# A cross attention with its context in six slices, its fold in halves and its first pieces moved ahead

## What was changed

The context is subtracted in six slices (three of 534, 534 and 533 columns for each of its two parts) and not in four of 800 or 801; it has a semaphore for each part, and each part is loaded as soon as its buffer is free. Context 1 is loaded during the mixture of experts, context 2 after the stacked keys and queries of batch 0, and the weights of the next stage after the keys of batch 1. The casts stand in pairs 0, 1, 3 and 4 of a batch (for the first in 2 to 5, as before). The fold is in two halves: the first four pairs in iteration 6 of the batch itself, the other four in iteration 2 of the next, and its result lies at the end of the two banks of the pieces. The queries stay in PSUM; four pieces of batch 0 go ahead of their multiplication. The first piece of a batch may start before the last one of the batch before it is evicted. The table of the exponent is loaded by a small instruction at the start.

```diff
             def _(sp):
-                load_context(sp, d, early, 0)
+                for b in range(2):
+                    for part in range(2):
+                        load_context(sp, d, early, b, part)
...
-NSPLIT = 4
+NSPLIT = 6
+THIRD = 534
...
+def load_context(sp, d, c, b, part):
+
+    if b > 0:
+        sp.wait_ge(c.split, 1 + (b - 1) * NSPLIT + 3 * (part + 1))
+        sp.wait_ge(c.cast, 1 + (b - 1) * 4 + 2 * (part + 1))
+    if part == 0:
+        sp.dma_start(c.stA[:, :], d["ctxT"][bass.ds(b, 1), 0:P].rearrange("o p c -> (o p) c")).then_inc(c.a_in, 16)
+    else:
+        for s in (0, 64):
+            sp.dma_start(c.stB[s:s + 64, :], d["ctxT"][bass.ds(b, 1), P:DC].rearrange("o p c -> (o p) c")).then_inc(c.b_in, 16)
+
...
+def context_arrived(eng, c, b, part):
+
+    if part == 0:
+        eng.wait_ge(c.a_in, (b + 1) * 16)
+    else:
+        eng.wait_ge(c.b_in, (b + 1) * 32)
...
-    return hi[:, 0:M], src[:, :]
 
 
...
-    pool.wait_ge(c.cast, 1 + b * 2 + n // 2 + 1)
+    part, third = n // 3, n % 3
+    hi, lo, src = ((o.ah, o.al, c.stA), (o.bh, o.bl, c.stB))[part]
+    s = slice(THIRD * third, min(THIRD * third + THIRD, M))
+    pool.wait_ge(c.cast, 1 + b * 4 + part * 2 + min(third + 1, 2))
     pool.tensor_tensor(lo[:, s], src[:, s], hi[:, s], ALU.subtract).then_inc(c.split, 1)
 
 
 def split_context(pool, c, b, o):
 
...
-        pool.tensor_copy(*high_context(pool, c, b, o, part)).then_inc(c.cast, 1)
+    for part, (hi, src) in enumerate(((o.ah, c.stA), (o.bh, c.stB))):
+        context_arrived(pool, c, b, part)
+        pool.tensor_copy(hi[:, 0:M], src[:, :]).then_inc(c.cast, 2)
     for n in range(NSPLIT):
         low_context(pool, c, b, o, n)
...
-        pF = pUF[:, 128:128 + KC * NQ].rearrange("p (n i) -> p n i", n=KC)
+        pF = [pK[:, 1 - n, BANK - NQ:BANK] for n in range(KC)]
...
-                        if p == PAIRS - 1 and not first and not last:
-                            next_context(b + 2)
+                        if p == 5 and not first and not last:
+                            load_context(sp, d, c0, b + 2, 0)
                         if j == 0:
...
-
-                def next_context(b):
-                    sp.wait_ge(split, 1 + b * NSPLIT)
-                    sp.wait_ge(cast, 1 + b * 2)
-                    load_context(sp, d, c0, b)
-
-                next_context(1)
+                    if not first and not last:
+                        load_context(sp, d, c0, b + 2, 1)
+
                 sp.dma_start(ks[SHIFT:P, :, :].rearrange("p a c -> p (a c)").bitcast(F32), d["x1_ones"]).then_inc(ones_in, 16)
+                stack_keys(0, True, False, range(0, 3))
                 sp.wait_ge(qcl_done, 2 * KC)
-                for j in range(4):
-                    stack_queries(j)
-                    stack_keys(0, True, False, range(j, j + 1))
-                next_context(2)
-                stack_keys(0, True, False, range(4, PAIRS))
-                load_weights(m, d, sp, "a1")
+                stack_queries(0)
+                stack_keys(0, True, False, range(3, 4))
+                stack_queries(1)
+                stack_keys(0, True, False, range(4, 6))
+                stack_queries(2)
+                stack_keys(0, True, False, range(6, PAIRS))
+                stack_queries(3)
+                for part in range(2):
+                    load_context(sp, d, c0, 2, part)
                 for b in range(1, B - 2):
                     stack_keys(b, False, False)
+                    if b == 1:
+                        load_weights(m, d, sp, "a1")
                 for b in (B - 2, B - 1):
                     stack_keys(b, False, True)
...
                         par = t // PAIRS
-                        if not last and 3 <= t % PAIRS < 3 + NSPLIT:
-                            low_context(pool, c0, b + par + 2, hl[par], t % PAIRS - 3)
+                        s = t % PAIRS - (2 if b + par == 0 else 1)
+                        if not last and 0 <= s < NSPLIT:
+                            low_context(pool, c0, b + par + 2, hl[par], s)
...
                     if i == 0:
                         pe.wait_ge(split, 1 + (b + 1) * NSPLIT)
-                        pe.wait_ge(cast, 1 + (b + 1) * 2)
-                    pe.wait_ge(kv_lo, 1 + b * NP + max(i - ahead, 0))
+                        pe.wait_ge(cast, 1 + (b + 1) * 4)
+                    if i in (6, 15) and b > 0:
+                        pe.wait_ge(f_done, 1 + (b - 1) * KC + (i == 15))
+                    pe.wait_ge(kv_lo, 1 + max(b * NP + i - ahead, 0))
...
                                 pe.wait_ge(kv_lo, 1 + (b + par + 1) * NP)
-                                pe.wait_ge(f_done, 1 + (b + par) * KC)
                         pe.wait_ge(low_done, 1 + (k0 + t) * 2 + part + 1)
...
-                    def fold_rows(par):
-
-                        pe.wait_ge(u_done, 1 + k0 + (par + 1) * PAIRS)
-                        for n in range(KC):
-                            for a in range(2):
-                                mm = pe.matmul(pF[:, n, :], u[:, par % 2, a, 4 * n:4 * n + 4, :].rearrange("p a c -> p (a c)"), fold,
-                                               start=(a == 0), stop=(a == 1))
+                    def fold_rows(par, n):
+
+                        pe.wait_ge(u_done, 1 + k0 + par * PAIRS + 4 * (n + 1))
+                        if b + par + n < B - 1:
+                            pe.wait_ge(kv_lo, 1 + (b + par + n + 1) * NP + (3 if n else 12))
+                        for a in range(2):
+                            mm = pe.matmul(pF[n], u[:, par % 2, a, 4 * n:4 * n + 4, :].rearrange("p a c -> p (a c)"), fold,
+                                           start=(a == 0), stop=(a == 1))
                         mm.then_inc(f_mm, 1)
...
-                        if least <= t - 3 and (t - 3) % PAIRS == PAIRS - 1:
-                            fold_rows((t - 3) // PAIRS)
                         valued = least <= t - 2 < T2
-                        first_pair = (t - 2) % PAIRS == 0
-                        if valued and not first_pair:
+                        if valued:
                             values(t - 2, 0)
                         if before:
                             turned_scores(t - 1, 0)
+                        if least <= t - 3 and (t - 3) % PAIRS == PAIRS - 1:
+                            fold_rows((t - 3) // PAIRS, 1)
                         beside_piece(t, 0)
-                        if valued and first_pair:
-                            values(t - 2, 0)
...
                         if valued:
                             values(t - 2, 1)
+                        if t % PAIRS == 6 and t < T2:
+                            fold_rows(t // PAIRS, 0)
                         beside_piece(t, 1)
...
+                for i in range(4):
+                    piece(0, 0, i, RING[i], 4)
                 for n in range(KC):
                     for c in range(KC):
                         mm = pe.matmul(pE[:, n, :], m.late["x1_wq"][:, c, P * n:P * n + P], m.xnT[:, c, :], start=(c == 0),
                                        stop=(c == KC - 1))
                     mm.then_inc(q_mm, 1)
-                for i in range(NP):
+                for i in range(4, NP):
                     piece(0, 0, i, RING[i % 5], 4)
                 pe.wait_ge(kv_lo, 1 + NP)
-                pe.wait_ge(q_done, KC)
+                pe.wait_ge(qcl_done, 2 * KC)
...
+                    def folded(par, n):
+
+                        act.wait_ge(f_mm, 1 + (b + par) * KC + n + 1)
+                        if b + par + n < B - 1:
+                            act.wait_ge(kv_mm, 1 + (b + par + n + 1) * NP + (5 if n else 14))
+                        act.activation(oT[:, n, bass.ds((b + par) * NQ, NQ)], pF[n], ACT.Identity,
+                                       bias=m.late["x1_bv"][:, n:n + 1]).then_inc(f_done, 1)
 
...
-                        if t - 3 >= least and (t - 3) % PAIRS == PAIRS - 1:
-                            par = (t - 3) // PAIRS
-                            act.wait_ge(f_mm, 1 + b + par + 1)
-                            for n in range(KC):
-                                act.activation(oT[:, n, bass.ds((b + par) * NQ, NQ)], pF[:, n, :], ACT.Identity,
-                                               bias=m.late["x1_bv"][:, n:n + 1]).then_inc(f_done, 1)
+                        if t % PAIRS == PAIRS - 1 and t < T2:
+                            folded(t // PAIRS, 0)
                         if t >= least + 1:
                             beside_piece(t - 1, 1)
-                        if not last and t % PAIRS in (2, 3, 4, 5):
-                            next_high(t // PAIRS, (t % PAIRS - 2) // 2, t % 2)
+                        casts = (2, 3, 4, 5) if b + t // PAIRS == 0 else (0, 1, 3, 4)
+                        if not last and t % PAIRS in casts:
+                            n = casts.index(t % PAIRS)
+                            next_high(t // PAIRS, n // 2, n % 2)
                         if before:
```

(82 more changed lines are left out.)

## What the kernel has to compute

```python
    def _L1_xattn_ref(x, y, Wq, bq, Wkv, bkv, Wo, bo):
        import jax, jax.numpy as jnp
        import numpy as np
        N_HEADS = 16
        b, l, d = x.shape
        m = y.shape[1]
        h = N_HEADS
        dh = d // h
        q = (jnp.einsum('bld,ed->ble', x, Wq) + bq).reshape(b, l, h, dh)
        kv = (jnp.einsum('bmc,ec->bme', y, Wkv) + bkv).reshape(b, m, h, 2 * dh)
        k, v = (kv[..., :dh], kv[..., dh:])
        scale = 1.0 / jnp.sqrt(jnp.asarray(dh, x.dtype))
        att = jax.nn.softmax(jnp.einsum('blhd,bmhd->blmh', q, k) * scale, axis=2)
        out = jnp.einsum('blmh,bmhd->blhd', att, v).reshape(b, l, d)
        return jnp.einsum('bld,ed->ble', out, Wo) + bo
    ...
    x = x + _L1_xattn_ref(_layernorm(x, axis=-1), ctx_768, L1_xattn_Wq, L1_xattn_bq, L1_xattn_Wkv, L1_xattn_bkv, L1_xattn_Wo, L1_xattn_bo)
```

## Baseline

| | |
|---|---|
| time, median of 3 runs | 1063.52 us (1063.03 to 1066.39) |
| the profiled execution, its time | 1063.65 us |
| its span | 1061.5 us |
| mean granted TensorE clock | 0.985 |
| PE busy | 977.0 us (92%) |
| PEld busy | 689.8 us |
| DVE busy | 644.7 us |
| ACT busy | 583.4 us |
| POOL busy | 648.5 us |

### Profiler output for the unedited kernel

How to read it: one execution, slowest core, us unless ns; L and a number is a source line. 1 busy time by engine, 2 the same in 40 slices (tenths; PEclk the granted TensorE clock), 3 DMA queues, 4 the chain that set the end, 5 groups by cost and what they waited for, 6 DMA issues and landing times. The chain is left out here.

```text
span 1061.5 us, 24969 instructions
## 1 busy us (share of the span) xinstructions
PE 977.0 (92%) x10077; PEld 689.8 (65%) x10077; DVE 644.7 (61%) x1408; ACT 583.4 (55%) x917; POOL 648.5 (61%) x368
## 2 busy tenths in 40 slices
PE   6779999999999999999998887899999999998987
PEld 2247777777777777777557554566666666776564
DVE  4635555555555555553576666677777787865676
ACT  4545555555555555553452525666776776642656
POOL 4247777777778686873131834679878878774000
PEclk9899999999999999999998999999999999999999
DMA  9169999989999999683500219644354352302000
GB/s 322 62 118 178 174 177 172 178 174 172 175 174 184 178 168 170 128 127 57 174 2 2 63 34 213 172 126 116 81 130 122 71 133 56 86 3 85 1 2 20
DMA packets 243841, 126.87 MB, mean 120 GB/s; under 512 B 223200, under 2 KB 224752, under 8 KB 242544
## 3 DMA queue, kind: packets, MB, share of 16 engines
q1 hardware_dynamic: 243728, 125.29, 56.2%
HBM read 48.94 MB, written 0.52 MB: 47 GB/s over the span
## 5 line engine op out<-in xcount | busy, mean ns | idle before, releaser
L433 POOL TENSOR_TENSOR pl<-prob,ph 128x1604 bf16<-128x1604 f32 x64 | 206.7, 3229 | 117.4 <-ACT ph L631 117.4
L1420 POOL TENSOR_TENSOR x_low<-x_prob 128x1024 bf16<-128x1024 f32 (+1 forms) x128 | 198.9, 1575 | 69.9 <-ACT x_prob L1620 66.4
L624 ACT ACTIVATE prob<-pS,nmax 128x1604 f32<-128x1604 f32 x64 | 102.3, 1598 | 200.7 <-DVE nmax L690 200.7
L526 PE MATMUL pU<-ctx_nh,pth 128*128 128x192 bf16 (+1 forms) x832 | 204.8, 246 | 0.0
L526 PE MATMUL pU<-ctx_nh,ptl 128*128 128x192 bf16 (+1 forms) x832 | 204.6, 246 | 0.0
L526 PE MATMUL pU<-ctx_nl,pth 128*128 128x192 bf16 (+1 forms) x832 | 204.5, 246 | 0.0
L498 PE MATMUL pS<-ctx_ah,quA 128*128 128x400 bf16 (+1 forms) x512 | 152.1, 338 | 9.5 <-ACT prob L624 6.1
L664 DVE TENSOR_REDUCE mx<-pS 128x1 f32<-128x802 f32 x128 | 127.2, 994 | 24.7 <-PE pS L506 13.4
L674 DVE TENSOR_SCALAR u<-pU,rinv 128x192 f32<-128x192 f32 x64 | 26.7, 418 | 145.8 <-PE pV L534 140.5
L631 ACT ACTIVATE ph<-prob 128x1604 bf16<-128x1604 f32 x64 | 98.6, 1540 | 5.9
L498 PEld LDWEIGHTS pS<-ctx_ah,quA 128*128 128x128 bf16 x512 | 50.3, 98 | 61.0 <-issue 23.2
(11 more groups left out here) (437 smaller groups left out, 2318.2 us busy)
## 6 DMA issues: line engine op xcount, KB each, us to landing
x_ks<-x_kh SPq DMA_DIRECT2D x128, 100.1 KB, 2.2
stN<-in_ctxn SPq DMA_DIRECT2D x24, 288.0 KB, 3.6
x_ks<-x_kl SPq DMA_DIRECT2D x64, 100.1 KB, 2.2
x_stA<-in_ctxT SPq DMA_DIRECT2D x8, 800.5 KB, 5.7
x_stB<-in_ctxT SPq DMA_DIRECT2D x16, 400.2 KB, 7.5
stA<-in_ctxT SPq DMA_DIRECT2D x8, 400.5 KB, 4.2
stA<-in_ctxT SPq DMA_DIRECT2D x8, 400.0 KB, 4.1
stN<-in_ctxn SPq DMA_DIRECT2D x8, 384.0 KB, 4.0
```

The lines of the kernel that those rows point to most:

```text
L433: pool.tensor_tensor(pl[:, k, 0:M0], prob[:, k, :], ph[:, k, 0:M0], ALU.subtract).then_inc(lo_done, 1)
L526: mm = pe.matmul(pU[:, 0:DC], pr[0:w, k, n, :], cx[0:w, n, :], start=(n == 0 and a == 0), stop=(n == MC - 1 and a == 2))
L624: act.activation(prob[:, k, :].rearrange("p (n c) -> p n c", n=4), banks[:, :, 0:KW], ACT.Exp, bias=nmax[:, k:k + 1], scale=SCALE, accum_o ...
L1420: pool.tensor_tensor(low[:, k, chunks, :], prob[:, k, chunks, :], high_bits(k, chunks), ALU.subtract).then_inc(low_done, 1)
```

## Forecast, written ahead of the run

TensorE was taken to bound the second cross attention, with idle time to recover; 14.4 us from six batches, 0.8 us from the last two boundaries and 3 us at the start made about 18 us: 1045 us, range 1038 to 1054.

## Measured

The kernel now needs 1.7% less time.

The changed kernel takes 1045.8 us in the median of four runs (1044.14 to 1046.72), the kernel before 1064.1 us: a ratio of 0.9825, 95% interval 0.9804 to 0.9846. The profiled execution took 1044.14 us, with a span of 1042.5 us against 1061.5 us: 19.0 us less.

The account below looks back on a forecast made before the run.

Parts of the forecast that it names:

- What bounds the stage: Second cross attention, steady batch: TensorE bounds it, busy 34.57 of 37.80 us; GpSimd causes half of the 3.23 us idle.
- Slices: Pairs with a context slice: six slices bring GpSimd from 4.73 to about 4.2 us a pair, giving about 1.6 us a batch.
- Boundary: Between batches: folding in halves and the finer wait at the first piece give, say, 0.8 us a batch.
- The row that was to bear it out: Profile row of the batch without slices, 34.37 us busy in 36.00, cited as support for the gain per batch.
- The start: Start of the stage: ScalarE's waits of 6.80 and 4.06 us for stacked keys shrink; 3 us net.
- 2.4 us for batch 0: Batch 0's share of the gain of 2.4 us expected for each of six batches, 14.4 us in all.
- The new wait of ScalarE for context 2: At the start: context 2's load is issued last and its cast precedes the exponents, so a new wait was expected; unsized.
- The last two boundaries: End of the loop over pairs: the last two batch boundaries give about 0.8 us in all.

## Afterwards

### Why the prediction came out near the measured time, and where its terms were off

The forecast was 1045 us (1038 to 1054); measured were 1045.8 us. The sum of 18 us came out, but two of its terms did not: that for the boundary of a batch was too small by about as much as that for the start with batch 0 was too large. That they cancelled was luck. The gains below are differences of the same work, ScalarE's first exponents of a batch's second pair, in the profiles before and after.

- **What bounds the stage.** The prediction took TensorE's busy time, 34.57 us, as the floor of a batch of 37.80 us, with GpSimd holding it up in the four pairs that carry a slice of context. The mechanism was right: the batch is now 34.70 us, and a pair with a slice takes 4.28 us, not 4.73.
- **Slices, 1.6 us a batch expected.** The trace of before bears this out: its four pairs with a slice took 4.66 to 4.73 us, and the same pairs take 4.28 to 4.30 us in the changed kernel, 1.7 us in all. With four slices put back alone, in earlier pairs than before, the batch grew by only 1.2 us, since one of the long pairs fell on a pair that is long anyway.
- **Boundary, 0.8 us a batch expected.** This is the term that was mis-sized most. By the lengths of the pairs it brought 1.47 us: 0.42 in the pair with the first piece and 1.05 in the two at the fold. Counted by what is left when the 1.2 us of the slices are taken off, it brought 1.9 us. The wait at a first piece, put back alone, cost 1.0 us a batch and 6.0 us of time, since TensorE stood for 0.96 us at each first piece; the whole fold, put back alone, cost 0.3 us a batch. The rest goes with the cast that stood between the fold and the exponents, for which TensorE waited 0.78 us; that share was not tried alone. The prediction took half of the idle time that the slices left over, by guess.
- **The row that was to bear it out.** The batch without slices was read as 36.00 us with 34.37 us busy. That window holds 485 matmuls where a batch has 467, so it is longer than a batch. From second pair to second pair (898.79 to 933.17 us), that batch took 34.38 us, 3.4 us less than a steady one: the trace of before had room for more than the 2.4 us that were forecast, and 3.0 us came.
- **The start, 3 us expected, and 2.4 us for batch 0.** Together 3.9 us instead of 5.4. The first exponents came 4.29 us earlier, with the wait of 6.80 us for stacked keys gone; so is the one of 4.06 us behind them. A table load of 1.28 us right ahead of the first exponents, which the prediction did not count, was moved away as well. The new wait of ScalarE for context 2 was foreseen but not sized: it was 6.52 us, and put the second pair 1.16 us behind that of the kernel before. TensorE's granted clock was 0.53 for the 5 us after it; a lowered clock was not new, for it was 0.68 from 675 to 680 us before. With that load left out the kernel took 1039.21 us, 6.6 us less.
- **The last two boundaries, 0.8 us expected.** About 0.2 us, from there to the end of the span.

The main cause of the measured outcome: steady batches of 34.7 us instead of 37.8, which make 14.9 of the 19.0 us of the span in five batches. In the changed kernel six slices instead of four are worth 1.2 of the 3.1 us, the finer wait at a first piece 1.0 and the fold in halves 0.3; each was measured by taking it back, and with all three back the batch is 37.1 us and the kernel takes 1060.94 us. The last 0.7 us were not isolated. In the kernel before, the slices held up more and the first piece less (1.7 and 0.4 us). The slices stood in other pairs there, which no run tried alone; their sum, 2.1 to 2.3 us, is nearly the same either way.

The Trainium skill, "Perfetto Trace Analysis", section "Identifying the Most-Contended Engine", says that matmul busy time is a bad measure of how near TensorE is to its limit; the trace agrees, for the same 467 matmuls of a batch count as 34.57 us busy before and 33.92 us after, so the floor of 34.57 us, or 4.32 us a pair, was not a hard one, and pairs of 4.28 to 4.30 us followed one another. The Trainium skill, "TensorE: Matmul & The Clock Gate", section "Part 1: The HAM clock gate", says that the throttled state is the default and that activity releases it; the trace agrees, with a granted clock of 0.53 after the idle 5 us and of 1.00 where the idle time was taken away.

### What to carry to other kernels

Where a helper engine does background work in slices beside a loop, compare its sum in the fullest iteration with the pace of the bounding engine, and cut the slices until the sum fits below it: here 4.73 us became 4.28 us with the same total work. Look then at the first item of each round: a wait written for the steady case ("all but the last are done") may become "all are done" there. What such a wait is worth depends on what stands beside it: it was 0.51 us in the kernel before, next to a pair that was held up anyway, and 0.96 us when it was put back into the changed kernel. So compare the same pair in both traces as well, and take as a mark of progress only work that stands at the same place in both: by the fold, whose place had changed, the start seemed to gain 0.9 us where it gained 3.9. A load moved behind others has to be followed to the in-order engine that needs it: 6.5 us of wait at the start cost 6.6 us of the kernel's time.

### What was not expected of the hardware

Leaving out one load moved the end of batch 0 forward by 7.7 us in the profile (707.91 to 700.19), more than the 6.52 us wait that it took away: TensorE ran at a granted clock of 0.53 for 5 us behind that wait, and at 1.00 without it. The medians of the two kernels differ by less, 6.6 us. GpSimd's subtraction of 801 columns took 1.71 us and of 534 columns 1.20 us, 1.9 ns a column between the two, so by an estimate from these two sizes about 0.2 us of a slice do not depend on its columns. Six slices take 7.2 us of GpSimd a batch and four took 6.8 us, and the kernel was still faster.
